# A recommender kernel: label loads issued by ScalarE in its own queue, last factors by GpSimd, other sharing of weight blocks and other spacing of the attention steps

## The chip, the core and the metric

The kernel runs on one core of a Trainium2 chip. The core has TensorE (PE, matrix products into PSUM), VectorE (DVE), ScalarE (ACT), GpSimd (POOL) and SyncE (SP, which here only issues transfers), and 16 DMA engines that move data between HBM and SBUF. Each engine works through its own instructions in order and waits on semaphores for the others. The metric is device time in microseconds, the median of several runs; lower is better.

## What is computed

From 50 embedding tables rows of 300 numbers are gathered for 512 examples; two attention pools and a chain of products with pairwise crosses give a vector per example, which is multiplied with 200 label vectors; a small tower follows.

```python
def _attn_pool(x, mask, w_a, b_a, w_b):
    score = jnp.exp((x @ w_a + b_a) @ w_b)
    score = jnp.where(mask == 0, PAD, score)
    p = jax.nn.softmax(score, axis=1)
    return jnp.einsum('bne,bn->be', x, p[..., 0])
q1, q2 = _attn_pool(x, mask, w1, b1, w2), _attn_pool(x, mask, w3, b3, w4)
h = jnp.concatenate([q1, q2], axis=1) @ w5 + b5
f6 = h @ w6 + b6
g = (v @ v.T)[iu, ju]                      # iu, ju: all 44850 pairs i < j of 300
cross = h[:, iu] * h[:, ju] * g
f7 = cross @ w7 + b7                       # w7: 44850 x 300
out8 = jnp.concatenate([f6, f7], axis=1) @ w8 + b8
z = jnp.einsum('bu,bku->bk', out8, label_embedding)   # labels: 512 x 200 x 300
h = jnp.maximum(jnp.concatenate([z, dense_ctx], axis=1) @ W_top1 + b_top1, 0.0)
y = jnp.maximum(h @ W_top2 + b_top2, 0.0) @ W_top3
```

All numbers are float32. The two large inputs are w7 (in blocks of 768 KB) and the labels (123 MB, in 80 chunks of 1.5 MB, 20 for each batch tile).

## The kernel before

The 512 examples are four batch tiles `t` of 128. The pairs are cut into 71 units: 69 windows of five 128-row pieces and two odd ones (`LAST`). A **visit** loads the weight block of one unit once (`w7_load`, five buffers `raw`, `RAWS = 5`) and uses it for one or two batch tiles; `VISITS` is the list in order, and `JOIN` and `ALONE` say from which window on a block is shared by batch tiles 0 and 1, or 2 and 3. Blocks of tiles 1 and 2 are shared below `JOIN`. `TILES` are the (visit, batch tile) pairs in the order of TensorE, 284 of them, here called tiles; `x` counts them. For each, VectorE makes `cross` (`cross_tile`, five buffers, so it can be five tiles ahead) out of the factors `first` and `second` (both loaded from `h_rows`, a copy of h in HBM), and TensorE multiplies the five pieces with the weights (`multiply`, L1110). ScalarE scales each weight block by g (`scale`, L896), two visits ahead; while the attention runs, in visits of one batch tile, only three of five pieces (`scaled`), and VectorE puts g into the other two (L754).

The order of all other work hangs on `x`. `place_attention` spreads the attention of examples 128 to 511 among the tiles: scores on VectorE (L695), absolute sums on ScalarE (L842), sums on TensorE (L1068); a batch of five takes 9 pieces in the first two groups and then 13. It ends in `h_products`, at tile `H_AT[t]` (34, 60 and 84). When a batch tile has its last product (`DONE`, tiles 95, 185, 233 and 283), a **chain** follows (`CHAIN`): ScalarE copies the accumulator (L935), TensorE transposes it (L1118), ScalarE copies that (L940), TensorE multiplies with w8, VectorE takes `o8` (L793). From then on VectorE multiplies the labels of that batch tile (`label_chunk`, L810) at the tiles in `LABELS_AT`, every third or fourth one. 49 chunks are used among the tiles, the rest after them, then with help from GpSimd (L661) and ScalarE (L951). Labels lie in eight buffers, most of them in space that the attention used before; chunk c can be loaded when chunk c - 8 is used.

SyncE issues nearly all transfers in one queue, in the order written: weights, each after TensorE is done with the visit five before (`s_cf`), second factors, first factors, the odd units' factors (`last_load`, ten small transfers into `room`, for batch tile 0 behind the last `h_products`, for the others when `DONE[t - 1]` has been crossed), the tower's weights, and the labels (L570): eight from tile `later(H_AT[3], 16)` on, one to a weight load, then one for each chunk used. GpSimd issues the gathers (L650). `later(x, n)` is the tile that is n pieces after x.

## Time and profile before

| | |
|---|---|
| runs | 1109.64 us median of 3 (1108.11 to 1110.91) |
| the profiled execution | 1104.44 us, of which its span is 1102.4 us |
| TensorE, VectorE, ScalarE, GpSimd busy | 923.1, 716.3, 583.9, 295.9 us |
| bytes moved | 334.36 MB, 303 GB/s over the span |
| granted TensorE clock, mean | 0.935 |

Times count from the span's start. A line such as L1110 is that of the listing above. Busy times of different engines overlap. "idle" and "waited for" name what ended an engine's idle time; SPq, ACTq and POOLq are the sequencers that issue transfers, and a transfer's own time is from its issue to its landing. The page's 40 slices are 27.6 us each, with the busy share in tenths.

### The profile page before, as it was taken

The numbers are of one execution on the slowest core, as the hardware profiler recorded it, in microseconds if no ns is written. First come the engines' busy times: TensorE is split into PE (matmuls) and PEld (weight loads), VectorE is DVE, ScalarE is ACT, GpSimd is POOL, SyncE is SP. The second block draws the span as 40 slices with busy tenths as digits, with TensorE's granted clock in tenths as the row PEclk, the third lists the DMA queues.
The fourth block names the chain that finished last, engine by engine and source line by source line (L and its number), as shares of the span: only waits on it lengthen the run. The fifth ranks groups of instructions, "written<-read, shape, count | busy, mean of one in ns | idle before, by whom it ended". The sixth has DMA issues, their size and how long they took to land.

```text
span 1102.4 us, 13371 instructions
## 1 busy us (share of the span) xinstructions
PE 923.1 (84%) x3698; PEld 684.4 (62%) x3698; DVE 716.3 (65%) x2686; ACT 583.9 (53%) x1607; POOL 295.9 (27%) x315
## 2 busy tenths in 40 slices
PE   1485989999999999689999999999998989983212
PEld 0254656777777777467777777777776666662212
DVE  4872997886966432159788633396874656769873
ACT  2633695667848323234444444454444677777543
POOL 7777747536440000000000000000000002324874
PEclk9687999999999999989999999999999999997555
DMA  8646988889755325899999965699899999998993
GB/s 260 220 116 170 362 291 296 301 302 331 238 180 170 121 99 165 331 361 421 414 416 385 388 257 166 207 404 364 322 348 344 414 412 408 413 392 351 424 428 143
DMA packets 95166, 334.36 MB, mean 303 GB/s; under 512 B 10746, under 2 KB 53124, under 8 KB 84852
## 3 DMA queue, kind: packets, MB, share of 16 engines
q1 hardware_dynamic: 84724, 302.45, 72.4%
q0 software_dynamic: 9600, 30.73, 9.0%
q8 instruction: 29, 0.48, 0.2%
q10 hardware_dynamic: 768, 0.34, 0.1%
q14 instruction: 45, 0.37, 0.1%
HBM read 332.53 MB, written 0.95 MB: 303 GB/s over the span
## 4 chain that ended last, share of the span: by engine, by line
PE 64%; DMA 16%; DVE 9%; POOL 5%; issue 3%; ACT 1%; SPq 1%; POOLq 0%; ACTq 0%; DVEq 0%
PE acc L1110 51%; PE xp L1068 8%; DMA raw<-in_w 8%; DMA stream<-in_lab 6%; POOL stream L650 4%; DVE room L695 3%; DVE stream L810 2%; DMA second<-h_rows 2%; PE xp L1089 1%; DVE cross L751 1%; DVE cross L754 1%; PE xp L1169 1%; SPq L540 1%; ACT raw L896 1%; PE acc L1125 0%
## 5 line engine op out<-in xcount | busy, mean ns | idle before, releaser
L1110 PE MATMUL acc<-raw,cross 128*128 128x300 f32 (+1 forms) x2840 | 742.2, 421 | 38.7 <-DVE cross L754 20.0
L1110 PEld LDWEIGHTS acc<-raw,cross 128*128 128x128 f32 (+1 forms) x2840 | 541.0, 192 | 226.4 <-DVE cross L754 27.3
L896 ACT ACTIVATE raw<-raw,g 128x300 f32<-128x300 f32 (+1 forms) x882 | 400.1, 532 | 285.5 <-DMA raw<-in_w 280.7
L751 DVE TENSOR_TENSOR cross<-first,second 128x640 f32<-128x640 f32 (+1 forms) x276 | 216.5, 804 | 192.3 <-PE acc L1110 105.9
L661 POOL TENSOR_TENSOR stream<-stream,o 128x300 f32<-128x300 f32 x66 | 57.9, 907 | 654.5 <-DMA stream<-in_lab 649.3
L650 POOL DMA_INDIRECT stream<-in_pair,idx x200 | 202.9, 1014 | 113.7 <-issue 59.4
L810 DVE CUSTOM_DVE_ANT_0 stream<-stream,xp 128x300 f32<-128x300 f32 x494 | 195.0, 462 | 10.1 <-DMA stream<-in_lab 9.8
L695 DVE SCALAR_TENSOR_TENSOR room<-stream,wsc 128x300 f32<-128x300 f32 x400 | 165.9, 472 | 14.8 <-DMA stream<-in_pair,idx 14.8
L1068 PE MATMUL xp<-stream,early 128*128 128x301 f32 x400 | 110.1, 426 | 10.5 <-DVE early L727 10.5
L842 ACT ACTIVATE xp<-stream 128x300 f32<-128x300 f32 x200 | 84.2, 421 | 42.4 <-DMA stream<-in_pair,idx 37.3
L1068 PEld LDWEIGHTS xp<-stream,early 128*128 128x128 f32 x400 | 77.6, 195 | 38.1 <-DVE early L727 12.1
L727 DVE TENSOR_TENSOR early<-mask,room 128x640 f32<-128x640 f32 x40 | 32.8, 823 | 51.5 <-PE xp L1068 45.7
L810 DVE DVE_READ_ACCUMULATOR2_ANT z<- 128x1 f32 x692 | 57.5, 83 | 0.0
L1143 PE MATMUL xp<-ident,z 128*100 128x128 f32 x8 | 2.7, 333 | 62.4 <-ACT stream L951 46.2
L951 ACT ACTIVATE stream<-stream 128x300 f32<-128x300 f32 x66 | 29.0, 442 | 26.0 <-POOL stream L661 26.0
L1143 PEld LDWEIGHTS xp<-ident,z 128*100 128x100 f32 x8 | 1.1, 140 | 63.4 <-issue 46.7
L842 ACT ACTIVATION_READ_ACCUMULATOR xp<-stream 128x1 f32 x200 | 37.3, 186 | 0.0
L695 DVE DVE_READ_ACCUMULATOR room<-stream,wsc 128x1 f32 x400 | 32.8, 82 | 0.0
L810 DVE CUSTOM_DVE_ANT_0 spare<-spare,xp 128x300 f32<-128x300 f32 x80 | 31.7, 462 | 0.8 <-DMA spare<-in_lab 0.8
L810 DVE CUSTOM_DVE_ANT_0 early<-early,xp 128x300 f32<-128x300 f32 x79 | 31.3, 462 | 1.2 <-DMA early<-in_lab 1.2
L732 DVE RECIPROCAL rden<-xp 128x1 f32<-128x1 f32 x8 | 1.4, 169 | 40.0 <-PE xp L1068 40.0
L754 DVE SCALAR_TENSOR_TENSOR cross<-first,g,second 128x128 f32<-128x128 f32 x88 | 26.8, 345 | 0.0
(84 smaller groups left out, 303.9 us busy)
## 6 DMA issues: line engine op xcount, KB each, us to landing
raw<-in_w SPq DMA_DIRECT2D x194, 750.0 KB, 7.1
stream<-in_lab SPq DMA_DIRECT2D x56, 1500.0 KB, 11.3
early<-in_lab SPq DMA_DIRECT2D x9, 1500.0 KB, 12.6
spare<-in_lab SPq DMA_DIRECT2D x9, 1500.0 KB, 14.2
second<-h_rows SPq DMA_DIRECT2D x44, 256.0 KB
second<-h_rows SPq DMA_DIRECT2D x50, 128.0 KB
raw<-in_lab SPq DMA_DIRECT2D x4, 1500.0 KB, 27.4
stream<-in_pair,idx POOLq DMA_INDIRECT x200, 4.8
```

The costliest lines, as they stand in the source:

```text
L650: pool.indirect_dma_start(stream[:, slot(j, n), 0:E], None, a[f"pair_{n}"], bass.IndirectOffsetOnAxis(idx[:, j * FP + n:j * FP + n + 1], 0))\
L661: ins = pool.tensor_tensor(sl, sl, o8[:, t % 2, :], ALU.mult)
L695: dve.scalar_tensor_tensor(junk[:, a2, :], stream[:, slot(j, n), 0:E], 1.0, wsc[:, a2, 0:E], ALU.mult, ALU.mult, accum_out=sa[:, j % 2, a2 ...
L727: dve.tensor_tensor(st[:, q % STS, :, :, :], left, right, ALU.mult).then_inc(s_st, 1)
L751: ins = dve.tensor_tensor(cross[:, x % CR, 0:n, :], first[:, t, DG * s:DG * s + n, :], other.unsqueeze(1).broadcast_to([P, n, P]), ALU.mult)
L754: ins = dve.scalar_tensor_tensor(cross[:, x % CR, k, :], first[:, t, DG * s + k, :], g[:, DG * u + k:DG * u + k + 1], other, ALU.mult, ALU ...
L810: ins = dve.tensor_tensor_reduce(sl, sl, o8p, 1.0, 0.0, ALU.mult, ALU.add, z[:, t % 2, at:at + 1])
L842: act.activation(ajunk, stream[:, slot(j, n), 0:E], ACT.Abs, accum_out=absum[:, j % 2, n:n + 1])\
L896: act.activation(tile, tile, ACT.Copy, scale=g[0:rows_of(u, k), DG * u + k:DG * u + k + 1])\
L951: ins = act.activation(sl, sl, ACT.Copy, accum_out=z[:, t % 2, at:at + 1])
L1068: ins = pe.matmul(xp[:, j % 2, 0:E + 1], st[:, q % STS, n, :, :].rearrange("p s b -> p (s b)"), stream[:, slot(j, GN * b + n), 0:E + 1], s ...
L1110: ins = pe.matmul(acc[:, t, 0:E], cross[0:rows, x % CR, k, :], raw[0:rows, v % RAWS, k * E:(k + 1) * E], start=False, stop=x == DONE[t] an ...
```

## The change

Five things. `JOIN` and `ALONE` go from 44 and 48 to 40 and 44: of the 69 windows, 29 instead of 25 are shared by batch tiles 0 and 1, 40 instead of 44 by 1 and 2, 25 instead of 21 by 2 and 3, and tile 0 has 40 visits alone instead of 44, tile 3 44 instead of 48. That makes 190 visits instead of 194, with the same 284 tiles. `DONE` becomes 99, 181, 237 and 283. From the third group among the tiles on, a batch of the attention takes 11 pieces instead of 13, so `H_AT` becomes 32, 54 and 76; visits that had three scaled pieces now have four (882 scales become 910), and `h_out` and the first factors follow h sooner, by 5 and 10 pieces instead of 8 and 12. `last_load` goes from SyncE to GpSimd's queue, behind the gathers. In ScalarE's loop the chain's copy stands ahead of the scale of the same tile instead of behind it. And the first 58 label loads are issued by ScalarE in its own hardware queue, at the tiles in the new table `LOADS_AT`: eight, one to a tile, from `later(H_AT[3], 10)` (tile 78) on, then one 10 pieces after each chunk used. SyncE issues the other 22 after its last weight load.

SyncE, behind the third h of the attention (names are the tile that is written and the one that is read), before:

```order
L500 DMA raw<-in_w 128x1500
L553 DMA first<-h_rows 128x5x128 x2
L559 DMA first<-h_rows 45x5x128 x2
L559 DMA first<-h_rows 36x5x128
L559 DMA first<-h_rows 2x5x128
L540 DMA room<-h_rows 125x1x128 x3
L540 DMA room<-h_rows 120x1x128 x2
L540 DMA room<-h_rows 125x1x128 x3
L540 DMA room<-h_rows 120x1x128 x2
L570 DMA stream<-in_lab 128x3000
L522 DMA second<-h_rows 128x2x256
L500 DMA raw<-in_w 128x1500
```

and now, from the same first factors on:

```order
L554 DMA first<-h_rows 128x5x128 x2
L560 DMA first<-h_rows 45x5x128 x2
L560 DMA first<-h_rows 36x5x128
L560 DMA first<-h_rows 2x5x128
L536 DMA second<-h_rows 128x2x256
L518 DMA raw<-in_w 128x1500 x2
```

The ten transfers into `room` and the labels are gone from this queue, and weights and second factors follow each other.

ScalarE, from the last h of the attention to behind the first chain (L881 and L879 take h, L935 and L933, L940 and L938 are the chain's two copies), before:

```order
L881 ACTIVATE hT<-xp,b5 100x128 x3
L886 DMA h_rows<-hT 100x128
L887 DMA h_rows<-hT 64x128
L896 ACTIVATE raw<-raw,g 128x300 x10
L896 ACTIVATE raw<-raw,g 125x300 x3
L896 ACTIVATE raw<-raw,g 120x300 x2
L896 ACTIVATE raw<-raw,g 125x300 x3
L896 ACTIVATE raw<-raw,g 120x300 x2
L896 ACTIVATE raw<-raw,g 128x300 x15
L935 ACTIVATE o<-acc 128x300
L940 ACTIVATE qT<-xp 100x384
L896 ACTIVATE raw<-raw,g 128x300 x205
```

and now, first the stretch behind that h, then the chain and the first label loads of the steady part:

```order
L894 ACTIVATE raw<-raw,g 128x300 x5
L477 DMA stream<-in_lab 128x3000 x2
L894 ACTIVATE raw<-raw,g 128x300 x5
L477 DMA stream<-in_lab 128x3000 x2
L894 ACTIVATE raw<-raw,g 128x300 x5
L477 DMA stream<-in_lab 128x3000 x2
L894 ACTIVATE raw<-raw,g 128x300 x5
L477 DMA early<-in_lab 128x3000
L477 DMA spare<-in_lab 128x3000
L894 ACTIVATE raw<-raw,g 128x300 x20
```

```order
L894 ACTIVATE raw<-raw,g 128x300 x10
L933 ACTIVATE o<-acc 128x300
L894 ACTIVATE raw<-raw,g 128x300 x5
L938 ACTIVATE qT<-xp 100x384
L894 ACTIVATE raw<-raw,g 128x300 x10
L477 DMA stream<-in_lab 128x3000
L894 ACTIVATE raw<-raw,g 128x300 x10
L477 DMA stream<-in_lab 128x3000
```

The eight first labels stand well ahead of the chain, two behind each scaled block, and the chain's first copy stands between two scaled blocks, one block of scales earlier than before.

The core of the diff:

```diff
-JOIN, ALONE = 44, 48
+JOIN, ALONE = 40, 44
...
-            size = 9 if j < 2 * AHEAD else 13
+            size = 9 if j < 2 * AHEAD else 11
...
-    return 3 if u < WN and hi - lo == 1 and ENDS[v] <= BUSY else tiles_of(u)
+    return DG - 1 if u < WN and hi - lo == 1 and ENDS[v] <= BUSY else tiles_of(u)
...
+LOADS_AT = {later(H_AT[BT - 1], 10) + c: c for c in range(SBUFS)}
+LOADS_AT.update({later(x, 10): c + SBUFS for x, c in LABELS_AT.items()})
+RELAYED = len([x for x in LOADS_AT if x < len(TILES)])
...
+        def label_load(engine, c):
+
+            n = label_slot(c)[0]
+            before = chunk_before(c)
+            if before is not None:
+                engine.wait_ge(s_lu, before + 1)
+                if shared(before + 1):
+                    engine.wait_ge(s_la, shared(before + 1))
+            engine.dma_start(labels(c), a["lab"][c]).then_inc(s_lab[n], 16)
...
-                    if earlier < later(H_AT[t], 8) <= now:
+                    if earlier < later(H_AT[t], 5) <= now:
                         h_out(t)
-                    if earlier < later(H_AT[t], 12) <= now:
+                    if earlier < later(H_AT[t], 10) <= now:
...
-                    if earlier < later(DONE[t - 1], 1) <= now:
-
-                        sp.wait_ge(s_cr, DONE[t - 1] + 1)
-                        last_load(t)
-                if earlier < later(H_AT[BT - 1], 16) <= now:
-
-                    sp.wait_ge(s_ws, NB * GROUPS)
-                    sp.wait_ge(s_hx, BT)
-                    last_load(0)
-                if now >= later(H_AT[BT - 1], 16) and sent < SBUFS:
-                    label_load(sent)
-                    sent += 1
...
-                while sent >= SBUFS and sent - SBUFS in LABEL_X and sent < MORE + SBUFS \
-                        and later(LABEL_X[sent - SBUFS], 8) <= now:
-                    label_load(sent)
-                    sent += 1
-            for c in range(sent, CHUNKS):
+            for c in range(RELAYED, CHUNKS):
...
-                label_load(c)
+                label_load(sp, c)
...
+            def last_load(t):
+
+                if t:
+
+                    pool.wait_ge(s_cr, DONE[t - 1] + 1)
+                pool.wait_ge(s_hp[t], 16)
+                pool.wait_ge(s_hw[t], 32)
...
+                            pool.dma_start(to[:, m, :], src).then_inc(s_last, 16)
+
+
+            pool.wait_ge(s_ws, NB * GROUPS)
+            for t in range(BT):
+                last_load(t)
...
             for x in range(len(TILES)):
+                if x in CHAIN:
+                    chain(*CHAIN[x])
                 v, t = TILES[x]
...
-                if x in CHAIN:
-                    chain(*CHAIN[x])
+                if x == later(H_AT[BT - 1], 10):
+
+                    act.wait_ge(s_ws, NB * GROUPS)
+                    act.wait_ge(s_hx, BT)
+                if x in LOADS_AT:
+                    label_load(act, LOADS_AT[x])
```

## Rows read from the trace of the kernel before

**Rows 1.** The page's 40 slices: busy tenths of TensorE and of the DMA engines

```profile
PE   1485989999999999689999999999998989983212
...
DMA  8646988889755325899999965699899999998993
```

**Rows 2.** Busy time by stage: stretch, its length, engines, granted clock, DMA

```profile
core 0: us, PE busy (x) PEld busy (x) DVE busy (x) ACT busy (x) POOL busy (x), PEclk, DMA share, GB/s
97.00:225.00 128.00, 108.95 (x408) 77.88 (x409) 102.30 (x422) 85.16 (x257) 81.82 (x81) 0.95 0.89 303
225.00:448.00 223.00, 222.95 (x952) 170.31 (x951) 129.93 (x439) 123.57 (x350) 49.41 (x47) 1.00 0.60 197
450.00:486.00 36.00, 22.81 (x82) 15.60 (x81) 10.68 (x33) 12.22 (x27) 0.00 (x0) 0.86 0.95 375
486.00:705.00 219.00, 219.00 (x869) 165.30 (x868) 142.65 (x471) 100.99 (x223) 0.00 (x0) 1.00 0.88 343
705.00:832.00 127.00, 126.37 (x532) 95.23 (x531) 97.77 (x370) 58.69 (x135) 0.00 (x0) 1.00 0.91 345
832.00:992.00 160.00, 141.50 (x552) 102.76 (x551) 95.20 (x314) 109.20 (x250) 23.58 (x21) 0.98 1.01 397
992.00:1102.00 110.00, 29.17 (x125) 22.44 (x124) 80.58 (x406) 57.38 (x242) 68.57 (x87) 0.60 0.80 338
```

**Rows 3.** The chain of waits: start us, us, what (longest pieces)

```profile
485.37 219.95 PE acc L1110 x870
...
1014.85 31.91 DMA stream<-in_lab
```

**Rows 4.** Waits from 425 to 490 us: total us, times, longest

```profile
ACT raw L896 <- DMA raw<-in_w: 32.5, 7, 14.1
...
DVE cross L763 <- DMA room<-h_rows: 11.0, 1, 11.0
...
PE xp L1118 <- ACT o L935: 10.9, 1, 10.9
```

**Rows 5.** Timeline of the first chain, and the second: start us, us, what

```profile
462.86 19.39 SPq L540 DMA_DIRECT2D room<-h_rows  x10
...
470.58 0.40 ACT L935 ACTIVATE o<-acc 128x300 f32<-128x300 f32 x1
...
704.03 0.40 ACT L935 ACTIVATE o<-acc 128x300 f32<-128x300 f32 x1
```

**Rows 6.** Groups by line and shape: busy us, mean ns, idle before

```profile
L896 ACT ACTIVATE raw<-raw,g 128x300 f32<-128x300 f32 x842 | 381.8, 532 | 262.1 <-DMA raw<-in_w 257.3 <-ACT hT L881 2.6 <-issue 1.3
L650 POOL DMA_INDIRECT stream<-in_pair,idx x200 | 202.9, 1014 | 113.7 <-issue 59.4 <-PE xp L1068 52.5 <-DVE idx L671 1.8
L810 DVE CUSTOM_DVE_ANT_0 stream<-stream,xp 128x300 f32<-128x300 f32 x494 | 195.0, 462 | 10.1 <-DMA stream<-in_lab 9.8
L751 DVE TENSOR_TENSOR cross<-first,second 128x640 f32<-128x640 f32 x232 | 191.5, 849 | 177.0 <-PE acc L1110 105.9 <-DMA second<-h_rows 70.8 <-issue 0.3
...
L754 DVE SCALAR_TENSOR_TENSOR cross<-first,g,second 128x128 f32<-128x128 f32 x88 | 26.8, 345 | 0.0
L751 DVE TENSOR_TENSOR cross<-first,second 128x384 f32<-128x384 f32 x44 | 25.0, 567 | 15.3 <-DMA second<-h_rows 15.3
```

**Rows 7.** Busy time in short stretches, columns as in rows 2

```profile
120.00:140.00 20.00, 17.12 (x63) 11.49 (x64) 20.00 (x88) 16.21 (x53) 15.43 (x16) 1.00 1.02 386
520.00:540.00 20.00, 20.00 (x80) 15.06 (x80) 17.08 (x66) 9.02 (x20) 0.00 (x0) 1.00 1.02 415
990.00:1000.00 10.00, 8.63 (x33) 5.71 (x34) 8.93 (x43) 7.52 (x22) 2.38 (x3) 1.00 0.63 259
```

**Rows 8.** Issues from 370 to 425 us, then 510 to 640: count, size, landing us

```profile
raw<-in_w SPq DMA_DIRECT2D x8, 750.0 KB, 4.1
...
raw<-in_w SPq DMA_DIRECT2D x26, 750.0 KB, 7.8
```

**Rows 9.** Issue of the labels, ns minimum, median and maximum

```profile
L570 SPq DMA_DIRECT2D stream<-in_lab x56: 327/432/2621, 447.6 to 1052.0; - x56
```

More of the change, by code:

```diff
@@ L473, in build, with h_rows_from @@
         TOPS = 7
+        def h_rows_from(row, t, *dims):
+            return bass.AP(h_rows.tensor, row * B + t * P, [[step * B, n] for step, n in dims] + [[1, P]])
         def last_buffers(n, kind):
@@ L500, in w7_load @@
                 sp.dma_start(raw[:, v % RAWS, :], a["w7"][VISITS[v][0]]).then_inc(s_raw[v % RAWS], 16)
-            def h_rows_from(row, t, *dims):
-                return bass.AP(h_rows.tensor, row * B + t * P, [[step * B, n] for step, n in dims] + [[1, P]])
             def second_load(f):
@@ L560, in first_left @@
                                  h_rows_from(LEFT + at % PERIOD, t, (1, count), (1, DG))).then_inc(s_fi[t][2], 16)
-            def label_load(c):
-                n = label_slot(c)[0]
-                before = chunk_before(c)
-                if before is not None:
-                    sp.wait_ge(s_lu, before + 1)
-                    if shared(before + 1):
-                        sp.wait_ge(s_la, shared(before + 1))
-                sp.dma_start(labels(c), a["lab"][c]).then_inc(s_lab[n], 16)
             h_out(0)
@@ L583, in _ @@
             first_left(0)
-            sent, filled = 0, SR
+            filled = SR
             for v in range(RAWS, len(VISITS)):
@@ L652, in _ @@
                         .then_inc(s_gat[s], 16)
+            def last_load(t):
[3 more added lines that the diff above has]
+                pool.wait_ge(s_hw[t], 32)
+                for n in range(len(LAST)):
+                    for kind in range(2):
+                        to, rows, ks = last_buffers(n, kind)
+                        for m, k in enumerate(ks):
+                            step = LAST[n][k][1]
+                            if kind == 0:
+                                src = h_rows_from(LAST_ROW[n] + step, t, (1, RUN), (0, DG))
+                            else:
+                                src = h_rows_from(EDGE + step, t, (1, RIM), (1, ARC))
+                            pool.dma_start(to[:, m, :], src).then_inc(s_last, 16)
+            pool.wait_ge(s_ws, NB * GROUPS)
+            for t in range(BT):
+                last_load(t)
             for c in range(len(LABEL_X), CHUNKS):
```

11 lines of the change are left out of this document (removed).

## The prediction

> **What bounds the kernel now.** I read the profile in four steps. First the page's slices [rows 1]: TensorE is near 9 for most of the span, but its last four are nearly empty while the DMA slices stay at 9, so one share does not tell the limit. Second, busy time by stage [rows 2]. From 225 to 448 us and from 486 to 705 us TensorE is busy without a gap; from 832 us to the end of the cross products (about 992 us) it works 141.5 of 160 us while the DMA share is 1.01; from 992 us on it has 29 us of work in 110 us and the DMA engines carry the labels. So there are two regimes: until the second batch tile is done (about 705 us) the products set the pace, afterwards the bytes do. Third, the chain of waits [rows 3]: 219.95 us of products in one piece (870 records, ten to a tile, so 2.53 us per tile), and at the end waits for label loads, one of 31.9 us. Fourth, the one hole between: from 450 to 486 us TensorE works 22.8 of 36 us [rows 2].
>
> That hole is the first chain (batch tile 0 leaves the accumulator). The waits [rows 4] and the timeline [rows 5] name its parts. VectorE waits 11.0 us for the late second factors (room, `last_load`). SyncE then issues `last_load(1)`, ten small DMAs that hold its queue for 19.4 us, with weight loads behind them. ScalarE, in order, waits for weights, 14.1 us at the longest and 32.5 us in seven waits, and can only behind such a wait copy the accumulator, at 470.58 us; TensorE waits 10.9 us for that copy.
>
> **The change part by part.** I work on the span of the profiled execution, 1102.4 us; that run took 1104.4 us with the 2 us around it, and the median of the runs is 1109.6 us, 0.5% more. Terms are added to the span and the difference is put on the median.
>
> *JOIN and ALONE 44, 48 to 40, 44.* Four more weight blocks are shared by batch tiles 0 and 1, four more by 2 and 3, four fewer by 1 and 2: 190 weight loads instead of 194, and the 284 tiles stay. Before the second chain stand 182 tiles instead of 186, and after it 102 instead of 98. Up to there TensorE sets the pace, so the second chain comes 4 x 2.53 = **10.1 us earlier** [rows 3]. After it, 77 weight loads and 52 label loads remain in both kernels, so the bytes of the regime that is bound by bytes are the same, and the end follows the second chain. The four tiles moved behind it lie under DMA time. Not quite all: from 705 to 832 us the DMA share is 0.91, 11 us open in 48 tiles [rows 2]; that stretch now has 56 tiles, so 13 us open: **+2**.
>
> *Chain ahead of scale, `last_load` to GpSimd, labels to ScalarE.* The copy no longer stands behind a scale that waits for weights: at its place ScalarE has scaled two visits ahead, four tiles or 10 us of products, so TensorE has work while ScalarE waits for the chain. `last_load(1)`, with the 19.4 us, leaves the queue of the weights. GpSimd is idle from 450 to 832 us [rows 2]; its own gather issues take 1.0 us each [rows 6], so ten last loads take some 10 to 15 us, and `last_load(0)` may now start when the attention sums are done, some 27 tiles before it is needed. At the first chain 36 - 22.8 = 13.2 us are open; from 705 to 832 us, where the second chain lies, only 0.6 us are [rows 2]. I keep 1 and take **-12**, bounds -13 and 0.
>
> *Attention steps of 11 products instead of 13 from the fifth group on, four scales instead of three.* ScalarE gets 28 more scales (910 instead of 882) of 0.532 us, 15 us [rows 6]; VectorE loses 48 scalar-tensor-tensor of 0.345 us and gets 40 tensor-tensor with 128 more columns, which by the two sizes shown (0.567 us for 384 columns, 0.849 us for 640) cost 0.14 us each: 11 us less in all [rows 6]. The work of the attention now ends 8 tiles (20 us) sooner in the order. ScalarE is busy 208.7 us from 97 to 448 us [rows 2]; 15 more and 20 us less room gives about two thirds, so scales stay covered on average. Bounds: TensorE has 19 us open from 97 to 225 us [rows 2], of which VectorE's lighter tiles, 0.2 us each over some 18 tiles, can give back 3. Against it, 20 visits of that stretch carry 0.532 us more on ScalarE, 10.6 us if none were covered; ScalarE has a third of the stretch free, so some 5 at worst. I take **+1**, near the cover, range -3 to +5.
>
> *The prefetch of eight labels.* It was issued from 447.6 us on [rows 9], between weight loads in one queue. Now ScalarE issues it at tiles 78 to 85, one each, some 20 tiles before the first chain, where the queues were at 0.60 of their time [rows 2]. Eight loads are 12.3 MB, 30 us at the 415 GB/s of a full stretch [rows 7]. Weights land in 4.1 us without labels beside them and in 7.8 us with them [rows 8], and of the five weight buffers about three (three visits, 15 us) are landed ahead of the one in use. So the price lies between 0 and 15 us; steady labels raise the landing by only 3.7 us, far below 15, and I take **+2**.
>
> *58 label issues on ScalarE.* One takes 0.43 us on SyncE [rows 9], 25 us in all; ScalarE is busy 101 of 219, 59 of 127 and 109 of 160 us in the three stretches [rows 2], so they are hidden there. If they were not, each would hold one scale by 0.43 us, and two visits (10 us) of scaled weights still lie ahead. The new wait on ScalarE is for VectorE's use of the chunk two tiles earlier; behind it stand scales. VectorE may run five tiles ahead of TensorE and a chunk costs it ten products of at most 0.462 us [rows 6], under two tiles, so it is done first: nothing.
>
> *One queue becomes two.* The second factors no longer stand behind 1.5 MB labels. Around 990 us the DMA share falls to 0.63 for 10 us [rows 7], 3.7 us open, when the last cross tile waits for such a factor and the labels wait for VectorE. I take **-2**, bounds -5 and 0. The Trainium skill (DMA: Bandwidth & Descriptors, Issuing engines are not separate DMA queues) says that DMAs from several engines share the same 16 DMA engines and that a second issuer saves only issue time; by it this term would be 0 and the time 2 us longer. No row here shows labels on a second queue.
>
> Sum: -10.1 + 2 - 12 + 1 + 2 - 2 = **-19 us**: span 1083, and 1109.6 - 19 = **1091 us** on the runs' median.
>
> **The rivals.**
>
> *The prefetch starves the weights (0.12).* If the eight labels pass first, or ScalarE is held at their issue as SyncE was for 19.4 us [rows 5], weights come 30 us late against 15 us in hand: +15 instead of +2, time 1104 us. For it: ScalarE's scales stand behind the issues. Against it: the issues are spread over eight tiles (20 us), and ScalarE, which paces them, itself waits for the same weights, so a late weight also delays the next label. The Trainium skill (the same page, Queues, rings and completion order) has each DMA engine take packets of its queues in turn; that would put labels beside the weights rather than ahead, between my term and this one. No run here shows it.
>
> *The hole stays (0.10).* If the first chain still waits, for the late last loads or a weight, the -12 is gone: 1103 us.
>
> *More is gained (0.12).* If all bounds fall well (-13, -3, 0, -5), the sum is -29: 1081 us.
>
> *Two queues side by side carry less (0.10, slower).* From 120 to 140 us gathers and weights run on two queues, full at share 1.02, and move 386 GB/s; from 520 to 540 us one queue at the same share moves 415 GB/s [rows 7]. The DMA time from 705 us on is 0.91 x 127 + 1.01 x 160 + 0.80 x 110 = 365 us [rows 2]; 415/386 makes it 27 us longer: -19 + 27 = +8, **1118 us**. It decides from 5% on, below 394 GB/s. Against it: gathers are small packets, which alone may explain 386; labels are the largest ones.
>
> *The change does nothing measurable (0.04)*: gains and losses within 0.3%, 1110 us.
>
> **How the numbers follow.** My forecast, 1084 to 1098 us, has 0.52. About 0.3% (3.3 us) is what a measurement of this kernel can tell from no change. Faster by more: forecast 0.52, more gained 0.12, and 0.18 of the 0.22 of the two middle rivals, whose 1103 and 1104 us lie under 1106.3: 0.82. Within: their other 0.04 and the last 0.04: 0.08. Slower: 0.10. The range 1079 to 1107 us leaves out the slower rival and a little at both ends.
>
> **What would show it.** Right: the second chain's copy near 685 us instead of 704.03 [rows 5]; the copy of the first chain within 1 us of the last product; no TensorE gap of 10 us there; DMA full from the first label of batch tile 3 to the end, and about as long from second chain to end as before (397 us). Wrong: weights landing over 15 us after issue at tiles 78 to 95; below 394 GB/s in full stretches; ScalarE without idle time from 105 to 200 us with TensorE waiting for scales.

## The result, and the profile after

The changed kernel took 1101.76 us (median, 1100.64 to 1102.82) beside 1110.23 us for the kernel before on the same chip: a ratio of 0.9927, interval 0.9909 to 0.9944, or 8.5 us faster. The forecast was 19 us faster. The two profiled executions stand only 2.7 us apart (1101.78 and 1104.44 us), since that of before lies at the low end of its runs' scatter; the places of the gains and losses are read from them, the sizes of the edits below from ratios. A difference of a few microseconds between two single executions can be scatter.

In the changed kernel L1114 is the products, L894 the scale, L933 and L938 the chain's copies, L477 a label load (L476 its wait), L550 the h write of SyncE, L554 the first factors behind it. Busy time by stage, columns as in [rows 2], cut at the end of the last h products (411.6), the first chain, the second, the third and the last product:

```profile
core 0: us, PE busy (x) PEld busy (x) DVE busy (x) ACT busy (x) POOL busy (x), PEclk, DMA share, GB/s
97.00:411.60 314.60, 294.27 (x1197) 218.89 (x1198) 217.36 (x800) 205.19 (x600) 138.17 (x138) 0.97 0.72 238
411.60:485.50 73.90, 63.15 (x244) 46.94 (x243) 18.02 (x24) 28.91 (x66) 6.88 (x10) 0.93 0.93 340
485.50:695.00 209.50, 208.87 (x827) 156.47 (x826) 142.19 (x486) 95.35 (x211) 6.87 (x10) 1.00 0.87 325
695.00:850.00 155.00, 154.37 (x643) 116.04 (x642) 116.53 (x439) 73.20 (x167) 6.86 (x10) 1.00 0.95 354
850.00:996.00 146.00, 128.60 (x505) 92.77 (x503) 88.90 (x323) 101.22 (x232) 21.08 (x25) 0.98 0.99 387
996.00:1099.60 103.60, 28.59 (x110) 21.72 (x109) 67.67 (x338) 53.44 (x230) 63.18 (x80) 0.57 0.79 327
```

The two regimes are those of [rows 2], and from 485.5 to 695 us TensorE lacks only 0.6 us. But from 411.6 to 485.5 us 10.75 us are open, nearly as many as the 13.2 of before, and the last stages are not shorter. The short windows tell where:

```profile
420.00:440.00 20.00, 19.42 (x77) 14.26 (x76) 2.63 (x4) 2.29 (x5) 0.00 (x0) 1.00 1.01 421
440.00:460.00 20.00, 9.83 (x31) 7.18 (x32) 5.51 (x7) 7.82 (x18) 0.00 (x0) 0.74 0.98 361
...
480.00:500.00 20.00, 19.37 (x78) 13.82 (x77) 8.62 (x31) 11.53 (x27) 0.00 (x0) 1.00 0.63 210
980.00:1000.00 20.00, 14.94 (x42) 9.25 (x42) 17.56 (x87) 9.52 (x27) 5.59 (x8) 0.76 0.54 196
1000.00:1020.00 20.00, 7.47 (x29) 5.14 (x28) 14.08 (x71) 14.22 (x66) 8.68 (x11) 0.67 0.92 360
```

The old hole at the first chain [rows 4, 5] is closed (480 to 500: 0.63 us open). A new one of 10.2 us stands at 440 to 460, and at 980 to 1020 the DMA engines, full before and after, are not full. The timeline of the copies (start, us, what, idle before it and its end) gives the balance: the first chain at 482.86, the second at 695.07 instead of 704.03 [rows 5], and from there to the end 404.5 instead of 398.4 us (JOIN put back, e4 below, gives 398.4 us too, in an execution at its median).

```profile
482.86 0.42 ACT L933 ACTIVATE o<-acc 128x300 f32<-128x300 f32 x1 [1.05 <-PE acc L1114]
695.07 0.42 ACT L933 ACTIVATE o<-acc 128x300 f32<-128x300 f32 x1 [1.50 <-PE acc L1114]
```

**The hole at 440.** The timeline of SyncE, ScalarE's queue, ScalarE, VectorE and TensorE, one or two rows each:

```profile
414.57 0.37 SPq L550 DMA_DIRECT2D h_rows<-hT  x1
437.66 1.72 SPq L554 DMA_DIRECT2D first<-h_rows  x2
...
442.70 0.93 SPq L518 DMA_DIRECT2D raw<-in_w  x2
...
413.62 0.54 ACTq L477 DMA_DIRECT2D stream<-in_lab  x1
...
415.18 0.73 ACTq L477 DMA_DIRECT2D stream<-in_lab  x1
424.96 0.82 ACTq L477 DMA_DIRECT2D stream<-in_lab  x2
...
449.48 0.55 ACT L894 ACTIVATE raw<-raw,g 128x300 f32<-128x300 f32 x1 [22.24 <-DMA raw<-in_w]
...
445.90 3.03 DVE L749 TENSOR_TENSOR cross<-first,second 128x640 f32<-128x640 f32 x4 [18.18 <-DMA second<-h_rows]
...
450.17 35.18 PE L1114 MATMUL acc<-raw,cross 128*128 128x300 f32 x130 [10.75 <-ACT raw L894]
```

ScalarE issues four labels from 413.62 to 415.9 us and two more at 424.96, not one to a tile. SyncE's small h write, issued between them, lands only 23.07 us later (chain of waits, below); until then SyncE stands at its wait for it (waits from 405 to 500 us, below), with the next weights and second factors behind. So ScalarE waits 22.24 us for a weight, VectorE 18.18 us for a second factor, TensorE 10.75 us. What SyncE would load there from that h, the first factors of batch tile 3, is not used for another 100 tiles.

```profile
414.57 23.07 DMA h_rows<-hT
```

```profile
SPq L554 <- DMA h_rows<-hT: 22.6, 1, 22.6
```

The hole costs more than its 10.75 us. From 450 to 455 us, right behind it, the granted clock is 0.56, near the lower of TensorE's two levels (1.2 and 2.4 GHz), and from 455 us on 1.00. The next 130 products take 35.18 us; in e12 below, where TensorE comes to the same place without a hole, 90 of them take 22.97 us, which is 33.2 for 130. So 2.0 us go with the lower clock, and with them the hole costs 12.75 us.

**The tail.** The waits of SyncE from 970 to 1015 us, and the chain's piece for the last weight:

```profile
SPq L476 <- ACT stream L949: 30.4, 5, 23.2
```

```profile
976.38 13.99 DMA raw<-in_w
```

The last weight takes 13.99 us to land, beside the last labels of ScalarE's queue (issued at 967.62 and 980.12 us), and the accumulator's last copy stands at 996.46 us where it was 996.43 before, though the second chain was 9 us sooner. ScalarE, in order, takes its share of the labels behind the products (L949) only after that; the label buffers are full, and SyncE waits 23.2 us for one. By bytes against 420 GB/s the DMA engines lose about 14.6 us between 975 and 1015 us (20 us at 272 GB/s and 20 at 261); in the kernel before about 5.6 (984 to 1004 us at 302). From 985 to 990 us the DMA share is only 0.30 while that last weight is still open, so bytes beside it do not explain its last microseconds; what did was not followed.

### The profile page after: what moved, and what is told of

The parts are those of the page before. It is cut to its first block, busy times and chain, and to the rows that moved or that the text cites. A ratio compares the mean times of both kernels' runs of the same rounds, so it can differ in the third digit from the quotient of the medians.

```text
span 1099.6 us, 13339 instructions
## 1 busy us (share of the span) xinstructions
PE 928.2 (84%) x3698; PEld 686.2 (62%) x3698; DVE 707.7 (64%) x2644; ACT 594.7 (54%) x1629; POOL 315.7 (29%) x352
## 3 DMA queue, kind: packets, MB, share of 16 engines
q10 hardware_dynamic: 9120, 89.43, 20.3%
q0 software_dynamic: 12288, 33.29, 10.2%
## 4 chain that ended last, share of the span: by engine, by line
PE 67%; DMA 17%; DVE 5%; POOL 4%; ACT 3%; issue 3%; SPq 0%; POOLq 0%; ACTq 0%; DVEq 0%
PE acc L1114 54%; PE xp L1072 9%; DMA raw<-in_w 8%; DMA stream<-in_lab 6%; POOL stream L625 4%; DMA h_rows<-hT 2%; DVE room L693 2%; PE xp L1093 1%; DVE cross L749 1%; ACT stream L949 1%; ACT raw L894 1%; PE acc L1129 1%; ACT xp L840 1%; PE xp L1173 1%; PE acc L1133 1%
## 5 line engine op out<-in xcount | busy, mean ns | idle before, releaser
L1114 PE MATMUL acc<-raw,cross 128*128 128x300 f32 (+1 forms) x2840 | 744.7, 421 | 50.5 <-ACT raw L894 28.1
L1114 PEld LDWEIGHTS acc<-raw,cross 128*128 128x128 f32 (+1 forms) x2840 | 541.1, 192 | 240.0 <-issue 30.4
L894 ACT ACTIVATE raw<-raw,g 128x300 f32<-128x300 f32 (+1 forms) x910 | 411.9, 532 | 272.9 <-DMA raw<-in_w 263.5
L625 POOL DMA_INDIRECT stream<-in_pair,idx x200 | 203.0, 1015 | 105.2 <-issue 58.8
L645 POOL DMA_DIRECT2D room<-h_rows x40 | 27.6, 1032 | 510.0 <-DVE cross L761 427.2
L659 POOL TENSOR_TENSOR stream<-stream,o 128x300 f32<-128x300 f32 x63 | 51.0, 841 | 129.6 <-DMA stream<-in_lab 129.6
L949 ACT ACTIVATE stream<-stream 128x300 f32<-128x300 f32 x63 | 27.6, 442 | 18.7 <-POOL stream L659 18.7
L865 ACT ACTIVATE q_sb<-xp,rden 128x300 f32<-128x300 f32 x8 | 4.0, 506 | 39.6 <-DVE rden L730 39.6
## 6 DMA issues: line engine op xcount, KB each, us to landing
early<-in_lab ACTq DMA_DIRECT2D x7, 1500.0 KB, 10.5
```

Of the source, the lines that this page charges most:

```text
L625: pool.indirect_dma_start(stream[:, slot(j, n), 0:E], None, a[f"pair_{n}"], bass.IndirectOffsetOnAxis(idx[:, j * FP + n:j * FP + n + 1], 0))\
L645: pool.dma_start(to[:, m, :], src).then_inc(s_last, 16)
L659: ins = pool.tensor_tensor(sl, sl, o8[:, t % 2, :], ALU.mult)
L894: act.activation(tile, tile, ACT.Copy, scale=g[0:rows_of(u, k), DG * u + k:DG * u + k + 1])\
L949: ins = act.activation(sl, sl, ACT.Copy, accum_out=z[:, t % 2, at:at + 1])
L1114: ins = pe.matmul(acc[:, t, 0:E], cross[0:rows, x % CR, k, :], raw[0:rows, v % RAWS, k * E:(k + 1) * E], start=False, stop=x == DONE[t] an ...
```

## The experiments

Each was timed in five rounds or more beside the kernel before, which took 1107.45 to 1108.88 us (medians) there; so ratios can be compared between rows, the times less well. Ratios are to the kernel before, with 95% intervals. The two last columns are from the profile, one execution each: the copy of the second chain, and from there to the end of the span.

| run | us | ratio | 2nd chain | to the end |
|---|---|---|---|---|
| before | 1110.23 | 1 | 704.03 | 398.4 |
| after | 1101.76 | 0.9927 [0.9909, 0.9944] | 695.07 | 404.5 |
| e1_first3_late | 1095.76 | 0.9895 [0.9875, 0.9915] | 687.99 | 403.7 |
| e2_prefetch_later | 1097.88 | 0.9903 [0.9885, 0.9922] | 691.61 | 403.6 |
| e3_labels_on_sp | 1093.56 | 0.9866 [0.9846, 0.9886] | 690.53 | 400.9 |
| e4_join_back | 1105.39 | 0.9980 [0.9962, 0.9997] | 705.27 | 398.4 |
| e5_chain_first | 1103.90 | 0.9959 [0.9945, 0.9974] | 700.72 | 401.2 |
| e6_last_on_pool | 1111.61 | 1.0029 [1.0014, 1.0044] | 707.37 | 400.4 |
| e7_spread | 1098.87 | 0.9903 [0.9882, 0.9923] | 694.35 | 403.0 |
| e8_sp_spread | 1095.10 | 0.9875 [0.9851, 0.9898] | 692.95 | 400.6 |
| e9_attn_back | 1109.11 | 1.0006 [0.9989, 1.0022] | 700.77 | 404.7 |
| e10_fewer_among | 1092.44 | 0.9851 [0.9831, 0.9870] | 694.91 | 397.5 |
| e11_sp_fewer | 1093.51 | 0.9861 [0.9838, 0.9884] | 691.20 | 399.7 |
| e12_sp_half | 1084.19 | 0.9777 [0.9755, 0.9798] | 682.06 | 400.1 |
| e13_half | 1095.85 | 0.9879 [0.9856, 0.9903] | 692.61 | 402.7 |
| e14_half_fewer | 1088.25 | 0.9830 [0.9807, 0.9853] | 688.07 | 396.3 |
| e15_sp_half_fewer | 1082.48 | 0.9771 [0.9749, 0.9792] | 684.10 | 400.2 |
| e16_sp_none | 1088.21 | 0.9821 [0.9796, 0.9846] | 685.24 | 400.9 |
| e17_half_later_fewer | 1084.50 | 0.9779 [0.9752, 0.9806] | 687.39 | 395.4 |
| e18_half_fewer_first3 | 1080.35 | 0.9748 [0.9728, 0.9768] | 682.22 | 394.9 |

**The hole: SyncE's wait, or the bytes?** First the waiting loads moved away (e1), the labels put behind the h write's landing (e2), and the labels back on SyncE (e3):

```diff
-                    if earlier < later(H_AT[t], 10) <= now:
+                    if earlier < later(H_AT[t], 10 if t < BT - 1 else 150) <= now:
```

> The changed kernel, with one edit: SyncE's loads of the first factors of batch tile 3, which stand behind its wait for that tile's h write, are due 150 tiles after the last h tile and not 10, so SyncE no longer stands at that wait (22.6 us in the changed kernel) with the raw and second loads queued behind it. Theory A, SyncE blocked behind a delayed h write: TensorE's idle 10.2 us in 440 to 460 and VectorE's wait of 18.2 us for second are gone, the chain at group 0 comes at about 685 and not 695, time about 1091 to 1094. Rival B, the eight labels' bytes themselves starve the weights: the hole stays within 3 us of 10.2, time 1099 to 1103. Third possibility: the hole goes but the time returns at the tail (all label buffers full, DMA open at 980 to 1000 for 9 us or more): the chain comes earlier, time 1097 to 1102.

```diff
-LOADS_AT = {later(H_AT[BT - 1], 10) + c: c for c in range(SBUFS)}
+LOADS_AT = {later(H_AT[BT - 1], 30) + c: c for c in range(SBUFS)}
```

> The changed kernel, with one edit: the first eight label loads are due 30 tiles after the last h tile, not 10, hence after the h write has landed and SyncE has gone on. Theory A (the h write is delayed by the burst of labels, and SyncE stands behind it): the h write lands in about 3 us as the other three do, no wait of SyncE over 5 us there, hole at 440 to 460 below 2 us, time about 1091 to 1095. Rival B (the labels' bytes starve the weights wherever they are put): a hole of 5 to 10 us some 20 tiles later, at 460 to 500, time 1098 to 1103.

```diff
+                while sent < RELAYED and sorted(LOADS_AT)[sent] <= now:
+                    label_load(sp, sent)
+                    sent += 1
...
-                if x in LOADS_AT:
-                    label_load(act, LOADS_AT[x])
```

> The changed kernel, with one edit: the 58 label loads among the products are issued by SyncE again, at the same places in the order of tiles; chain ahead of scale, joins and last loads on GpSimd stay. Tells what ScalarE's own queue brings. If the separate queue is what delays the h write (theory A), here the eight labels stand behind the h write in the same queue and cannot overtake it: no wait over 5 us of SyncE, hole at 440 to 460 below 4 us, and the time 1091 to 1098. Rival B (bytes starve the weights): the hole stays 5 to 12 us and the time is 1099 to 1106. If ScalarE's queue is worth something by itself (labels issued sooner, two rings), the time is above the changed kernel's by 3 us or more.

In e1 SyncE no longer stands there, and the hole shrinks, but not to nothing (windows, timeline, and the longest piece of the chain there):

```profile
420.00:440.00 20.00, 18.61 (x74) 13.68 (x72) 2.48 (x3) 2.29 (x5) 0.00 (x0) 1.00 1.01 419
440.00:460.00 20.00, 17.16 (x59) 12.66 (x60) 7.98 (x10) 9.90 (x22) 0.00 (x0) 0.83 1.02 405
```

```profile
442.84 35.42 PE L1114 MATMUL acc<-raw,cross 128*128 128x300 f32 x130 [4.23 <-ACT raw L894]
```

```profile
418.44 23.69 DMA raw<-in_w
```

A weight of 0.75 MB issued when four labels were open in the other queue (two more followed at 423.98 us) takes 23.69 us. So both count: with SyncE's wait moved away the idle time falls from 10.75 to 4.23 us and the second chain comes 7.1 us sooner; the 4.2 us that stay stand beside the labels' bytes. In the whole time e1 gains less, 0.0032 or some 3.5 us by the ratios. e2 and e3 agree: SyncE's wait is 4.6 and 4.5 us, yet TensorE loses 8.05 us at 471 (e2, the row below) and 5.2 us between 440 and 480 (e3). Theory A alone fell, and so did B alone.

```profile
471.46 9.27 PE L1114 MATMUL acc<-raw,cross 125*128 125x300 f32 x30 [8.05 <-ACT raw L894]
```

**Spread, halve, or move the prefetch.** Three tiles apart instead of one, on either queue:

```diff
-LOADS_AT = {later(H_AT[BT - 1], 10) + c: c for c in range(SBUFS)}
+LOADS_AT = {later(H_AT[BT - 1], 10) + 3 * c: c for c in range(SBUFS)}
```

> The changed kernel with one edit: the first eight label loads stand three tiles apart (7.6 us, with 3.6 us of transfer each) and not one. They still start at the same tile, on ScalarE. Theory A' (a burst of six labels, 9.2 MB or 22 us of transfer, is served ahead of what is issued after it: weights, h write): no hole at 440 to 460, weights land in 8 us at most there, the second chain's copy at 684 to 687, time 1089 to 1094. Rival B (the labels' bytes in any form cost the products their weights before the second chain): a hole of 5 us or more spread over 440 to 520, second chain at 690 or later, time 1097 to 1102.

> The changed kernel with two edits: label loads issued by SyncE again, and the first eight three tiles apart. In the run with the labels on SyncE the first eight still cost a hole of about 5 us and the tail's gap was 6.8 us against 14.6 us. If burst and queue are two separate costs, this gains both: second chain at 684 to 687, from there to the end 400 to 402 us, time 1085 to 1090. If they are one cost (whatever queue carries few labels in a row is good), the time is that of the spread loads on ScalarE within 2 us.

Spreading alone did not bring the hole to nothing, it moved it to the chain (TensorE of e7; the chain's second copy, L938, stands behind a scale that waited 9.39 us for a weight):

```profile
475.75 0.53 PE L1122 MATMUL xp<-ident,o 128*100 128x128 f32 x3 [2.26 <-ACT o L933]
...
487.80 3.37 PE L1133 MATMUL acc<-w,qT 100*128 100x300 f32 x6 [4.89 <-ACT qT L938]
```

On SyncE it changed nothing against e3. Then half of the eight behind the first chain (the edit shown), and all of them (`later(H_AT[BT - 1], 105) + c`), both with the labels on SyncE:

```diff
-LOADS_AT = {later(H_AT[BT - 1], 10) + c: c for c in range(SBUFS)}
+LOADS_AT = {later(H_AT[BT - 1], 10) + (c if c < 4 else c + 16): c for c in range(SBUFS)}
```

> The labels on SyncE as in the run that was fastest so far, and of the first eight loads only four before the first chain, the other four at the chain (tiles 98 to 101). If the price of the prefetch is its bytes ahead of the chain (full DMA queues at 420 to 475 us, about 5 us of TensorE idle there), half of the bytes fit into the three weight buffers in hand: idle below 2 us before the chain, second chain at 686 to 688, time 1088 to 1092. If the price moves with the four loads, to 490 to 520, the time stays at 1092 to 1096.

> Labels on SyncE, and none of the first eight before the first chain (tiles 97 to 104). If the cost is bytes ahead of the chain alone, the hole is gone as with four, second chain at 680 to 684. Against it the first labels are needed at tile 103, so VectorE may wait for them, 0 to 8 us with crosses behind that wait: time 1084 to 1092. If the loads cost what they cost wherever they stand, a hole of 5 us or more at 490 to 520 and 1090 or more.

Halving is worth 9 to 10 us against e3. Its windows show no hole, and the second chain, 682.06, is 3 us before the forecast's 685. Windows, and the piece of the chain of waits used above:

```profile
420.00:440.00 20.00, 20.00 (x81) 15.04 (x80) 5.78 (x7) 2.95 (x7) 0.00 (x0) 1.00 0.97 364
440.00:460.00 20.00, 19.86 (x79) 14.71 (x78) 6.66 (x11) 12.78 (x29) 1.53 (x3) 1.00 0.98 359
460.00:480.00 20.00, 20.00 (x81) 14.55 (x80) 3.96 (x6) 10.78 (x24) 5.35 (x8) 1.00 0.99 341
480.00:500.00 20.00, 19.37 (x77) 14.33 (x76) 19.97 (x79) 9.04 (x20) 0.00 (x0) 1.00 1.01 415
```

```profile
449.37 22.97 PE acc L1114 x90
```

The changed kernel's second chain is 13.0 us later than this one (695.07): 0.3 us are there already at the end of the h products, 10.75 are the hole and 2.0 the clock behind it. That is what the prefetch of the change costs against four loads ahead on SyncE.

With none ahead (e16) the hole before the chain is gone too, but TensorE loses 2.3 us at 511 for a weight behind the same burst, and the second chain is 3 us later. Of none, four and eight loads ahead four cost least, though the intervals of none (0.9821) and four (0.9777) still touch. That four is what the weights in hand cover is my reading; no run varies the weight buffers.

**The tail.** Labels 54 to 57 behind the last weight load:

```diff
-LOADS_AT.update({later(x, 10): c + SBUFS for x, c in LABELS_AT.items()})
+LOADS_AT.update({later(x, 10): c + SBUFS for x, c in LABELS_AT.items() if c + SBUFS < 54})
```

> The changed kernel with one edit: of the 58 label loads among the products the last four (54 to 57) are issued by SyncE after its last weight load. In the changed kernel all eight label buffers are full when the last weights are due, and the DMA engines stand open for about 14.6 us (by bytes against 420 GB/s) between 975 and 1015 us, where it was 5.6 us in the kernel before. Theory T (the last labels pass ahead of the last weights and fill the buffers too soon, so both the last products and the labels behind them come late): the last product ends 5 to 9 us sooner, the gap shrinks to 3 to 8 us, time 1093 to 1097. Rival (the gap is VectorE's, which must finish the last crosses before it frees a buffer, whatever the order of bytes): gap and time within 2 us of the changed kernel, 1100 to 1104.

> The labels on SyncE as in the run that was fastest so far, and the last four of the 58 behind the last weight load. By theory T the tail's gap there, 6.8 us, falls to 2 to 4 us: time 1089 to 1092. By the rival no change: 1092 to 1095.

```profile
960.00:980.00 20.00, 20.00 (x81) 15.07 (x80) 14.70 (x52) 19.28 (x45) 0.00 (x0) 1.00 0.93 328
980.00:1000.00 20.00, 15.13 (x68) 10.80 (x66) 20.00 (x105) 13.10 (x52) 11.33 (x15) 0.94 1.01 418
1000.00:1020.00 20.00, 4.51 (x18) 3.96 (x19) 14.96 (x75) 10.77 (x47) 15.18 (x20) 0.50 1.01 428
```

On ScalarE (e10, above) theory T holds: TensorE has its weights (20.00 of 20 us at 960 to 980), the last product ends 8 us sooner, DMA is full from 980 on, 0.0076 of the time is gained. On SyncE, whose loads already stood behind the weights in one queue, the time stays (0.9861 against 0.9866): at 980 to 1000 us the DMA engines are full there too (423 GB/s, 299 in e3), but about as much stands open some 20 us sooner (335 GB/s at 951 to 971 us, 412 in e3), so the gap only moves.

**ScalarE's queue.** Half the prefetch with the labels on ScalarE, without and with the held-back labels, and the latter on SyncE:

> The changed kernel (labels on ScalarE) with one edit: only four of the first eight labels before the first chain, the other four at tiles 98 to 101. If the number of labels ahead of the chain sets the price: TensorE's idle time of 10.8 us at 440 to 460 goes to below 2 us, second chain at 683 to 686, time 1089 to 1093 (the tail's gap stays). If ScalarE's own queue sets it (four loads within 2 us delay the h write and SyncE behind it all the same): SyncE's wait stays over 10 us, hole over 4 us, time 1095 to 1100.

> The changed kernel (labels on ScalarE) with both edits: half the prefetch before the chain, and labels 54 to 57 behind the last weight load. If the two losses are separate, they add: 1101.8 - 10 - 8 = 1082 to 1086. If the second queue has a price of its own beside them, the time stays 3 us or more above the run with halved prefetch on SyncE (1084.2), at 1087 or more.

> Labels on SyncE, half the prefetch before the chain, and labels 54 to 57 behind the last weight load. With the labels on SyncE the tail's gap was already small, and holding four back changed nothing by itself; so within 2 us of 1084.2. If the tail has become the bound again because the products are 9 us sooner: 1079 to 1082.

The same four labels that cost nothing on SyncE cost 4.7 us on ScalarE (e13, waits of SyncE and timeline of TensorE), where SyncE's wait for the h write is there again:

```profile
SPq L554 <- DMA h_rows<-hT: 18.8, 1, 18.8
```

The row is that of e14; in e13 it is 18.6 us, and TensorE's row at the hole's end is

```profile
446.86 3.69 PE L1114 MATMUL acc<-raw,cross 128*128 128x300 f32 x7 [4.71 <-ACT raw L894]
```

The second chain of e13 is 10.5 us later than that of e12, more than this hole. Its h products end 3.0 us later; behind the hole the granted clock is 0.59 from 446.8 to 451 us, and 130 products take 34.76 us instead of 33.2; 0.6 us more are waited for the chain's copy. With the hole that is 9.9 of the 10.5 us. With labels 54 to 57 held back, e14 gains 0.0049 on e13 on the same chip, and e15 nothing clear on e12, as e10 and e11 had it.

Is it the queue, or that wait? Labels still on ScalarE, once four tiles later (behind the landing), once with SyncE's wait moved away as in e1:

```diff
+LOADS_AT = {later(H_AT[BT - 1], 30) + (c if c < 4 else c + 12): c for c in range(SBUFS)}
```

> Labels on ScalarE, four of the first eight before the first chain and four held back at the end, as in the run that gave 0.983; the first four stand at tiles 82 to 85 and not 78 to 81, so behind the landing of the h write. Theory W (the price is SyncE's wait for the delayed h write): SyncE's wait is 5 us or less, hole at 440 to 480 below 2 us, ratio 0.975 to 0.979 (1081 to 1086). Theory Q (labels on a second queue take their bytes from the weights beside them wherever they are): hole 3 us or more, ratio 0.981 to 0.986.

> Labels on ScalarE, four of the first eight before the first chain and four held back at the end, as in the run that gave 0.983; SyncE's loads of batch tile 3's first factors, with their wait for the h write, are due 150 pieces after h and not 10. Theory W: no wait of SyncE over 5 us there, hole below 2 us, ratio 0.975 to 0.979. Theory Q: raw weights issued behind the four labels land 14 us or more after issue, hole 3 us or more, ratio 0.981 to 0.986.

Theory W holds in both: SyncE's wait is 4.5 us in e17 (the row) and gone in e18, and TensorE lacks 1.5 and 0.7 us at 460 to 480, nothing at 420 to 460.

```profile
SPq L554 <- DMA h_rows<-hT: 4.5, 1, 4.5
```

Weights still land late in e18, up to 20.7 us after issue from 410 to 480 us, as theory Q had it, but TensorE does not stand still for them. e18 has the lowest time here, 1080.35 us, 2.5% below before and 1.8 points below the change; the intervals of e12, e15 and e17 overlap with its own. Its windows:

```profile
420.00:440.00 20.00, 20.00 (x81) 15.06 (x80) 6.42 (x8) 6.12 (x14) 0.00 (x0) 1.00 1.01 411
440.00:460.00 20.00, 20.00 (x81) 15.07 (x80) 6.74 (x10) 13.84 (x32) 2.76 (x5) 1.00 0.64 206
...
980.00:1000.00 20.00, 0.68 (x2) 0.42 (x3) 16.30 (x82) 13.85 (x63) 14.35 (x19) 0.53 1.01 428
```

With the labels held back, ScalarE's own queue may even be worth something: from the second chain to the end it is 394.9 to 397.5 us in e10, e14, e17 and e18, against 399.7 and 400.2 us with the same labels on SyncE (e11, e15). These are single executions; in the times it is not shown, since e18 (0.9748) and e15 (0.9771), and e10 and e11, have overlapping intervals.

**The other parts.** JOIN back; attention back; and, on the kernel before, the chain ahead of the scale alone and the last loads on GpSimd alone:

```diff
-JOIN, ALONE = 40, 44
+JOIN, ALONE = 44, 48
```

> The changed kernel, with one edit: JOIN and ALONE as before (44 and 48), so that the first products of groups stand eight tiles later in the attention. My forecast had the join at -8 us net of +2 and of the attention's +1; by the trace the h products ended 16.0 us sooner where eight tiles are 20.2 us, so about 4 us of it is lost in the attention. Theory: 5 to 8 us slower than the changed kernel, about 1107 to 1110. Rival (the loads and not the tiles set the end, so that the join's gain is given back later): within 3 us of the changed kernel.

```diff
-            size = 9 if j < 2 * AHEAD else 11
+            size = 9 if j < 2 * AHEAD else 13
...
-    return DG - 1 if u < WN and hi - lo == 1 and ENDS[v] <= BUSY else tiles_of(u)
+    return 3 if u < WN and hi - lo == 1 and ENDS[v] <= BUSY else tiles_of(u)
```

> The changed kernel with the attention's spacing as before (13 pieces, three scales instead of four); all else as changed. The h products end eight tiles (20 us of products) later in the order, at about 427 to 430 us instead of 411.6. My forecast had this part at +1 (-3 to +5) on the grounds that the end follows the second chain, whose tile does not move. Theory 1 (that term holds): from 97 us to the second chain TensorE loses about as much as in the changed kernel, less 1 to 4 us of the attention's; time 1097 to 1103. Theory 2 (the earlier end gives the labels and the chain more time in a stretch whose DMA queues are half empty): the prefetch then falls nearer to the chain and costs more, time 1104 to 1110.

```diff
+                if x in CHAIN:
+                    chain(*CHAIN[x])
                 v, t = TILES[x]
...
-                if x in CHAIN:
-                    chain(*CHAIN[x])
```

> The kernel before with one edit: in ScalarE's loop the chain's copies stand ahead of the scale of the same tile. Tells which of the two parts closed the first chain's hole. If the order on ScalarE alone was the cause, TensorE's wait of 10.9 us for the copy goes to below 2 us and the time falls by 8 to 12 us, to 1096 to 1100. If the ten transfers in SyncE's queue (19.4 us, weights behind them) are the cause, a hole of 8 us or more stays, now as a wait for a scaled weight, and the time is within 3 us of before.

```diff
-                    last_load(0)
...
+            pool.wait_ge(s_ws, NB * GROUPS)
+            for t in range(BT):
+                last_load(t)
```

> The kernel before with one edit: the ten transfers of each last_load are issued by GpSimd and not by SyncE. If SyncE's queue was the cause of the first chain's hole, TensorE's wait of 10.9 us goes to below 3 us and the time falls by 7 to 12 us, to 1096 to 1101. If the order on ScalarE is the cause, the copy still stands behind a scale that waits for weights and the hole shrinks by less than half: time 1103 to 1109.

JOIN: the second chain is 10.2 us later without it (705.27), and the rest 6.1 us shorter. By the ratios it is 5.9 us slower without it, inside the first expectation's 5 to 8, while the gain is in part given back later, as the rival had it. Attention: theory 2, 1109.11 us. Its windows (97 to 428 reaches its last h products) show that the attention itself costs the same 19.5 us of TensorE, and that the hole has grown:

```profile
97.00:428.00 331.00, 311.54 (x1275) 231.89 (x1274) 227.79 (x848) 199.30 (x584) 140.32 (x139) 0.98 0.71 237
428.00:489.00 61.00, 45.44 (x173) 33.46 (x172) 11.32 (x16) 18.38 (x42) 6.88 (x10) 0.85 0.96 336
```

The first chain: TensorE's wait for the copy in e5, then in e6, where it was 10.9 us [rows 4]:

```profile
467.69 0.88 PE L1118 MATMUL xp<-ident,o 128*100 128x128 f32 x3 [4.63 <-ACT o L935]
```

```profile
470.92 0.88 PE L1123 MATMUL xp<-ident,o 128*100 128x128 f32 x3 [12.54 <-ACT o L940]
```

Neither closes it: the order on ScalarE gives 4.5 us, the move to GpSimd alone loses 3.2 us. Neither of my expectations for e6 had a loss. Why it loses was not tried further; the copy there still stands behind a scale, as the second one said, and the DMA share at 440 to 460 is already 1.06 instead of 0.82, with the labels, no longer behind the last loads, starting at 440.4 us and not at 447.6.

## Why the prediction was right and wrong

The sign and the wide range (1079 to 1107 us) held, the size did not: 8.5 us instead of 19, outside the forecast's 1084 to 1098. Two losses that were not forecast, in the prefetch and in the tail, stand against gains that were larger than forecast; that the result still fell into the range is in part luck. With both losses cured, e18 is some 28 us faster than before, where the forecast without its term for the prefetch would be 21.

*JOIN, -10.1 and +2.* The first number held (705.27 to 695.07, 10.2 us; to a tenth by luck, from two single executions). That the end follows the second chain did not: 6.1 us were given back behind it. By ratios the edit is worth 5.9 us (0.9927 against 0.9980).

*The first chain, -12.* Held: 0.63 us open at 480 to 500, 13.2 before. That neither part alone closes it was not said; e5 and e6 show it. No run has these two parts alone together.

*Attention, +1.* Held for the stage itself: TensorE lacks 20.3 us from 97 to 411.6, 19.1 us up to the same point before. Missed was what it does for the prefetch: h and labels come eight tiles sooner, and with the old spacing the hole is 15.6 instead of 10.7 us (e9). In the whole it is a gain of 0.0079, some 9 us, with the prefetch and the tail as changed.

*The prefetch, +2 in a range to 15.* This is the step that failed: 10.75 us of hole and 2.0 us of lower clock behind it, nearly the price of the rival "the prefetch starves the weights" (+15). The rival had half of the mechanism, the labels' bytes beside the weights (4.2 us in e1); the other half, SyncE's wait for the h write (the other 6.5 us of the hole), stood nowhere. My argument against that rival was that the issues are spread over eight tiles and that ScalarE paces them. But a place in ScalarE's order is no time: ScalarE was scaling two visits ahead, had its weights, and issued four labels in 2.3 us. And I put the bytes beside the weights only, where a third transfer, the h write, had SyncE behind it. With e18's two edits ahead of the chain the term is under 1 us (0.7 us open at 460 to 480). The prediction's sign for this failure, weights landing over 15 us after issue, came (18.5 us at the longest from 410 to 500 us), but it does not tell the kernels apart: before it is 23.6 us there, in e18, without a hole, 20.7. What tells is TensorE's wait.

*58 issues on ScalarE, 0.* Not seen as idle time of TensorE before the tail; but there the loads for labels 56 and 57 stood behind late scales (980.12 and 990.40 us), which may be a part of the tail's loss.

*Two queues, -2.* As changed, the sign was wrong: labels on SyncE gain 0.0061 (e3). With the wait and the tail cured, single executions are 2 to 5 us shorter in the tail on two queues; the times do not show it. The Trainium skill (DMA: Bandwidth & Descriptors, Issuing engines are not separate DMA queues) has it that a second issuer saves only issue time. No run here shows more bytes per time on two queues; what the second queue changed here is which transfer came first: the h write issued at 414.57 us landed behind labels.

*The slower rival, less bandwidth on two queues*, fell: at 860 to 940 us, with weights and labels on two queues, the full engines moved 410 GB/s, where one queue had moved 411; at 420 to 440 us they moved 421.

*The tail, about as long as before.* Wrong by 6 us in the profiled executions, and worth 0.0076, some 8 us, by e10. I counted bytes and assumed that the DMA engines would always have a label to load; the buffers were full while the last weights came late.

What stays open: how much of the attention's 9 us would remain with e18's cures (not run), where the 7 us come from that e18 has beyond the forecast's other terms, and why e6 loses.

## What to carry to other kernels

Where an engine issues a prefetch in its instruction order, ask how far ahead of the bound engine it runs: a table of places does not space loads in time. Before large loads go to another queue, list the small transfers that an in-order engine waits for in that stretch, and put such waits where their data is needed. Count a hole of TensorE at more than its length when the granted clock behind it is low. Ahead of a point that must not stall, prefetch only what the buffers in hand cover, and near the end let the last loads of the bound work go first.

## What the hardware showed

A small transfer on one queue can be held up by large ones on another. From 426 to 438 us of the changed kernel the DMA queues (packets, MB, share) were ScalarE's q10 and SyncE's q1:

```profile
q10 hardware_dynamic: 463, 4.98, 97.6%
q1 hardware_dynamic: 259, 0.13, 3.5%
```

From 414 to about 425 us a weight issued just before it was still open in its own queue; 0.13 of its 0.15 MB moved only from 426 us on. Label packets are 4.98 MB / 463 = 10.8 KB, those on q1, where only the h write was open, 0.13 MB / 259 = 0.5 KB. In packets the two queues are within a factor of two, in bytes 38 to 1; so a write of 150 KB took 23 us; with the labels behind it in SyncE's queue or issued later, SyncE waited 4.4 to 4.6 us for it (e12, e2). The Trainium skill (DMA: Bandwidth & Descriptors, Queues, rings and completion order) says that each DMA engine takes its queues in turn, packet by packet. The counts agree with that roughly, within that factor of two; I had read "in turn" as equal shares of bytes.
